# Pair products in spans of 128 rows, with w7 scaled on ScalarE and five tiles formed by one VectorE instruction

## The edit

The pairs are cut anew. A window is a span of 128 consecutive rows of h as the second factor; its five tiles take first factors shifted by 0 to 4 rows. So one second factor, broadcast, serves five tiles, and VectorE forms them in one instruction of 128x640. g is no longer multiplied there: ScalarE multiplies each w7 tile with g in place, once a visit. Pairs that windows don't reach are in two last units, whose factors are loaded apart. There are 71 units: 69 of five tiles of 128 pairs, and two of five smaller tiles; a batch tile takes 355 products instead of 359. 194 visits take 970 scalings. Batch tile 3 is alone for the last 48 windows and the last units. w7 gets five buffers of 750 KB in place of four of 900 KB, a DMA of second factors fills two windows, and the rows that come five times are no longer written. The attention steps on ScalarE are now placed by step of the pair loop. Label spacings are 13 and 20 products instead of 14 and 22, rounded up to whole steps of five products.

```diff
-DG, TP = 5, 125
+DG = 5
+LEFT, PERIOD = 2 * P, 45
+WINDOWS = [(s, DG * (r + 1) + P * s) for r in range(ROUNDS) for s in range(2)]
+WINDOWS += [(2, LEFT + DG * (m + 1)) for m in range(PERIOD // DG)]
+RUN, RIM, ARC = 25, 10, 12
+LAST = [[(0, 140), (0, 145), (0, 150), (1, 91), (1, 103)], [(0, 140), (0, 145), (0, 150), (1, 115), (1, 127)]]
+WN = len(WINDOWS)
-JOIN, ALONE = 34, 38
-VISITS = ([(u, 0, 1) for u in range(JOIN)] + [(u, 0, 2) for u in range(JOIN, HALVES)] + [(u, 1, 3) for u in range(JOIN)]
-          + [(u, 2, 3) for u in range(JOIN, ALONE)] + [(u, 2, 4) for u in range(ALONE, HALVES)]
-          + [(u, 3, 4) for u in range(ALONE)])
-RAWS = 4
-CR = 8
+JOIN, ALONE = 44, 48
+VISITS = ([(u, 0, 1) for u in range(JOIN)] + [(u, 0, 2) for u in range(JOIN, WN)] + alone(0)
+          + [(u, 1, 3) for u in range(JOIN)] + alone(1)
+          + [(u, 2, 3) for u in range(JOIN, ALONE)] + [(u, 2, 4) for u in range(ALONE, WN)] + alone(2)
+          + [(u, 3, 4) for u in range(ALONE)] + alone(3))
+RAWS = 5
+CR = 5
+SR = 3
...
-        x = later(x, 14 if c < 2 * LC else 22) if c % LC else max(later(DONE[t], 18), later(x, 14))
+        x = later(x, 13 if c < 2 * LC else 20) if c % LC else max(later(DONE[t], 18), later(x, 14))
...
-                row, again = DG * (r + 1) + TP * s, HD + DG * DG * (r + 1) + TP * s
-                src = bass.AP(h_rows.tensor, row * B + lo * P, [[B, P], [(again - row) * B, 2], [1, (hi - lo) * P]])
-                sp.dma_start(second[:, v % RAWS, :, 0:(hi - lo) * P], src).then_inc(s_se[v % RAWS], 16)
+                n, w = len(FILLS[f]), (hi - lo) * P
+                if u < WN:
+                    begin = WINDOWS[u][1]
+                    src = [[B, P], [1, w]]
+                    if n == 2:
+                        src[1:1] = [[(WINDOWS[u + 1][1] - begin) * B, 2]]
+                    to = second[:, f % SR, 0:2, 0:w] if n == 2 else second[:, f % SR, 0, 0:w]
+                    sp.dma_start(to, bass.AP(h_rows.tensor, begin * B + lo * P, src)).then_inc(s_se[f % SR], 16)
...
-                dve.scalar_tensor_tensor(chunks(cross[0:TP, x % CR, 0:(hi - lo) * P]), first[0:TP, lo:hi, k, :],
-                                         g[0:TP, TR * r + k:TR * r + k + 1],
-                                         chunks(second[0:TP, v % RAWS, again, 0:(hi - lo) * P]), ALU.mult, ALU.mult)\
-                    .then_inc(s_cr, 1)
+                    by = second[:, f % SR, sub, (t - lo) * P:(t - lo + 1) * P].unsqueeze(1).broadcast_to([P, DG, P])
+                    dve.tensor_tensor(cross[:, x % CR, :, :], first[:, t, DG * s:DG * (s + 1), :], by, ALU.mult)\
+                        .then_inc(s_cr, 1)
...
-                act.dma_start(again[0:at, :, bs], copies(hT[ECH - at:ECH, 2, bs])).then_inc(s_hc[t], 16)
-                act.dma_start(again[at:at + ECH, :, bs], copies(hT[:, 0, bs])).then_inc(s_hc[t], 16)
-                act.dma_start(again[at + ECH:REP, :, bs], copies(hT[0:REP - at - ECH, 1, bs])).then_inc(s_hc[t], 16)
+                act.dma_start(h_rows[E:E + ECH, bs], hT[:, 0, bs]).then_inc(s_hw[t], 16)
+                act.dma_start(h_rows[E + ECH:HD, bs], hT[0:rest, 1, bs]).then_inc(s_hw[t], 16)
+            def scale(v):
+                u = VISITS[v][0]
+                act.wait_ge(s_raw[v % RAWS], 16 * (v // RAWS + 1))
+                for k in range(tiles_of(u)):
+                    tile = raw[0:rows_of(u, k), v % RAWS, k * E:(k + 1) * E]
+                    act.activation(tile, tile, ACT.Copy, scale=g[0:rows_of(u, k), DG * u + k:DG * u + k + 1])\
+                        .then_inc(s_sc, 1)
...
+            LEAD = 2
...
+                if j == 0:
+                    folded()
+                    act.wait_ge(s_g, 1)
+                    for v in range(LEAD):
+                        scale(v)
...
             for x in range(len(TILES)):
+                v, t = TILES[x]
+                if t == VISITS[v][1] and v + LEAD < len(VISITS):
+                    scale(v + LEAD)
+                for step, j, b in SCALAR.get(x, ()):
...
             def multiply(x):
-                if n == 0:
-                    pe.wait_ge(s_raw[v % RAWS], 16 * (v // RAWS + 1))
                 pe.wait_ge(s_cr, x + 1)
-                for t in range(lo, hi):
-                    ins = pe.matmul(acc[:, t, 0:E], cross[0:TP, x % CR, (t - lo) * P:(t - lo + 1) * P],
-                                    raw[0:TP, v % RAWS, n * E:(n + 1) * E], start=False, stop=x == DONE[t],
-                                    skip_group_check=True)
+                for k in range(tiles_of(u)):
+                    if t == lo:
+                        pe.wait_ge(s_sc, SCALED[v] + k + 1)
+                    rows = rows_of(u, k)
+                    ins = pe.matmul(acc[:, t, 0:E], cross[0:rows, x % CR, k, :], raw[0:rows, v % RAWS, k * E:(k + 1) * E],
+                                    start=False, stop=x == DONE[t] and k == tiles_of(u) - 1, skip_group_check=True)
                 ins.then_inc(s_cf, 1)
```

More of the change, by code:

```diff
@@ new lines, with tiles_of @@
+WINDOWS = [(s, DG * (r + 1) + P * s) for r in range(ROUNDS) for s in range(2)]
+WINDOWS += [(2, LEFT + DG * (m + 1)) for m in range(PERIOD // DG)]
+KINDS = 3
+RUN, RIM, ARC = 25, 10, 12
+EDGE = LEFT + P - 2 * PERIOD
+LAST = [[(0, 140), (0, 145), (0, 150), (1, 91), (1, 103)], [(0, 140), (0, 145), (0, 150), (1, 115), (1, 127)]]
+LAST_ROW = [LEFT, LEFT + RUN]
+WN = len(WINDOWS)
+UNITS_OF_W7 = WN + len(LAST)
+HD = 464
+assert LEFT + 2 * RUN - 1 + E // 2 < HD and ROUNDS * DG * 2 == E
+def tiles_of(u):
+    return DG if u < WN else len(LAST[u - WN])
@@ new lines, in rows_of, with alone @@
+def rows_of(u, k):
+    return P if u < WN else (RUN * DG, RIM * ARC)[LAST[u - WN][k][0]]
+JOIN, ALONE = 44, 48
+def alone(t):
+    return [(WN + n, t, t + 1) for n in range(len(LAST))]
+VISITS = ([(u, 0, 1) for u in range(JOIN)] + [(u, 0, 2) for u in range(JOIN, WN)] + alone(0)
+          + [(u, 1, 3) for u in range(JOIN)] + alone(1)
+          + [(u, 2, 3) for u in range(JOIN, ALONE)] + [(u, 2, 4) for u in range(ALONE, WN)] + alone(2)
+          + [(u, 3, 4) for u in range(ALONE)] + alone(3))
@@ new lines @@
+RAWS = 5
+CR = 5
+SR = 3
+TILES = [(v, t) for v, (_, lo, hi) in enumerate(VISITS) for t in range(lo, hi)]
+ENDS = np.cumsum([hi - lo for _, lo, hi in VISITS]).tolist()
+BEGUN = np.concatenate([[0], np.cumsum([tiles_of(VISITS[v][0]) for v, _ in TILES])])
+SCALED = np.concatenate([[0], np.cumsum([tiles_of(u) for u, _, _ in VISITS])]).tolist()
+DONE = [max(x for x, (_, n) in enumerate(TILES) if n == t) for t in range(BT)]
+FILLS, FILL_OF = [], {}
+for v, visit in enumerate(VISITS):
+    u = visit[0]
+    if u % 2 and u < WN and VISITS[v - 1] == (u - 1,) + visit[1:]:
+        FILLS[-1].append(v)
+    else:
+        FILLS.append([v])
+    FILL_OF[v] = (len(FILLS) - 1, len(FILLS[-1]) - 1)
@@ L62, in later, with fill_parts, fill_count, place @@
+def fill_parts(f):
+    return 1 if VISITS[FILLS[f][0]][0] < WN else 2
+def fill_count(f):
+    return 16 * sum(fill_parts(n) for n in range(f % SR, f + 1, SR))
 def later(x, n):
     return int(np.searchsorted(BEGUN, BEGUN[min(x, len(TILES))] + n))
+def place(m):
+    return int(np.searchsorted(BEGUN, m, "right")) - 1
 GB = 64
@@ L85 @@
 ORDER = BIG + tuple(f for f in range(F) if f not in BIG)
[L88 to L96, removed]
-def pair_order():
[L101 to L108, removed]
+def pair_order():
+    p = np.arange(P)
+    row = np.zeros((2, UNITS_OF_W7, DG, P), int)
+    for u in range(UNITS_OF_W7):
+        for k in range(tiles_of(u)):
+            if u < WN:
+                s, begin = WINDOWS[u]
+                row[0, u, k] = k + (P * s + p if s < 2 else LEFT + p % PERIOD)
+                row[1, u, k] = begin + p
+            else:
+                kind, step = LAST[u - WN][k]
+                if kind == 0:
+                    n = LAST_ROW[u - WN] + p // DG
+                    row[0, u, k], row[1, u, k] = n + p % DG, n + step
+                else:
+                    n = EDGE + p // ARC
+                    row[0, u, k], row[1, u, k] = n, n + step + p % ARC
+    i, j = row % E
+    there, seen = np.zeros(i.shape, bool), np.zeros((E, E), bool)
+    for u in range(UNITS_OF_W7):
+        for k in range(tiles_of(u)):
+            for n in range(rows_of(u, k)):
+                lo, hi = sorted((i[u, k, n], j[u, k, n]))
+                there[u, k, n] = lo < hi and not seen[lo, hi]
+                seen[lo, hi] = True
+    assert there.sum() == PAIRS
+    return i, j, there
 def label_slot(c):
@@ L142, in tensor, with scalar, maximum @@
         TENSOR.setdefault(x, []).append(step)
+    def scalar(x, *step):
+        SCALAR.setdefault(x, []).append(step)
+    def maximum(x, j):
+        vector(x, "max", j, 0)
+        scalar(x, "softmax", j, 0)
     def weighed(x, j, b):
@@ L268, in build @@
         ones = sb("ones", [1, P])
+        side = sb("side", [P, 1])
+        wsc = sb("wsc", [P, 2, E + 1])
+        room = sb("room", [P, 10 * P])
```

(119 more changed lines are left out.)

203 lines of the change are left out of this document (86 added, 117 removed).

## The computation

```python
e = stack([tbl_n[ids[:, n]] for n in range(50)], axis=1)        # 512 x 50 x 300
mask = sign(sum(abs(e), axis=2))[..., None]
q1, q2 = attn_pool(e, mask, w1, b1, w2), attn_pool(e, mask, w3, b3, w4)   # softmax over the 50
h = concatenate([q1, q2], axis=1) @ w5 + b5                     # 512 x 300
f6 = h @ w6 + b6
iu, ju = triu_indices(300, k=1)                                 # 44,850 pairs
g = (v @ v.T)[iu, ju]
cross = h[:, iu] * h[:, ju] * g
f7 = cross @ w7 + b7                                            # w7 is 44,850 x 300
out8 = concatenate([f6, f7], axis=1) @ w8 + b8
z = einsum('bu,bku->bk', out8, label_embedding)                 # labels are 512 x 200 x 300
hh = relu(concatenate([z, dense_ctx], axis=1) @ W_top1 + b_top1)
y = relu(hh @ W_top2 + b_top2) @ W_top3
```

## The kernel as it stood

| | |
|---|---|
| time, median of 3 | 1098.95 us (1097.67 to 1100.88) |
| profiled execution, and its span | 1096.29 us, 1094.5 us |
| PE, DVE, ACT, POOL busy | 937.1, 825.0, 190.8, 288.1 us |
| pair products on PE (L969): busy; idle before | 754.9 us; 35.2 us, of it 30.2 for DVE's cross (L642) |
| cross on DVE (L642), 946 instructions | 364.6 us |
| ACT sum of absolute values (L723), each | 424 + 187 ns, 200 of them |
| ACT copy of 128x300 with sum, SBUF to SBUF (L830) | 441 ns |
| DMA moved | 342.07 MB, mean 313 GB/s |
| chain that ended last, from 862.82 us on | DMA second<-h_rows 6%, DMA stream<-in_lab 6%, the rest under 5% each |

### Profiler output for the unedited kernel

One profiled execution on the slowest core, in us unless ns is written; L12 is line 12 of the kernel. 1 busy time (PEld: TensorE's weight loads), 2 busy tenths in 40 slices (PEclk: granted clock), 3 DMA queues, 4 the chain that ended last, 5 costly groups with the idle time before them and its releaser, 6 DMA issues. The chain is left out here.

```text
span 1094.5 us, 12919 instructions
## 1 busy us (share of the span) xinstructions
PE 937.1 (86%) x3730; PEld 683.2 (62%) x3730; DVE 825.0 (75%) x3258; ACT 190.8 (17%) x719; POOL 288.1 (26%) x312
## 2 busy tenths in 40 slices
PE   0575889999999999999999999999999998885212
PEld 0254547677677777777777777677777676653212
DVE  4860998987977444439999954598899688889874
ACT  2533250414514000000000000000000000006543
POOL 7777727556630000000000000000000002224874
PEclk9788899999999999999999999999999999998555
DMA  8645987989855436998999995799999999998993
GB/s 254 223 116 159 311 306 271 313 307 313 316 188 164 143 126 190 413 414 296 404 408 412 417 378 172 244 363 391 356 376 408 399 390 408 407 404 330 426 427 160
DMA packets 102757, 342.07 MB, mean 313 GB/s; under 512 B 10787, under 2 KB 65325, under 8 KB 92446
## 3 DMA queue, kind: packets, MB, share of 16 engines
q1 hardware_dynamic: 88974, 308.45, 73.7%
q0 software_dynamic: 9600, 30.73, 9.3%
q10 hardware_dynamic: 4112, 2.06, 0.7%
HBM read 338.22 MB, written 2.98 MB: 312 GB/s over the span
## 5 line engine op out<-in xcount | busy, mean ns | idle before, releaser
L969 PE MATMUL acc<-raw,cross 125*128 125x300 f32 x2872 | 754.9, 420 | 35.2 <-DVE cross L642 30.2
L969 PEld LDWEIGHTS acc<-raw,cross 125*128 125x128 f32 x2872 | 539.3, 190 | 237.0 <-DVE cross L642 40.5
L642 DVE SCALAR_TENSOR_TENSOR cross<-first,g,second 125x128 f32<-125x128 f32 (+1 forms) x946 | 364.6, 424 | 151.8 <-PE acc L969 112.7
L536 POOL DMA_INDIRECT stream<-in_pair,idx x200 | 203.8, 1019 | 106.9 <-issue 58.2
L551 POOL TENSOR_TENSOR stream<-stream,o 128x300 f32<-128x300 f32 x63 | 50.2, 828 | 661.0 <-DMA stream<-in_lab 654.6
L691 DVE CUSTOM_DVE_ANT_0 stream<-stream,xp 128x300 f32<-128x300 f32 x497 | 196.1, 460 | 8.8 <-DMA stream<-in_lab 8.5
L585 DVE SCALAR_TENSOR_TENSOR junk<-stream,wsc 128x300 f32<-128x300 f32 x400 | 169.2, 465 | 16.4 <-DMA stream<-in_pair,idx 16.4
L928 PE MATMUL xp<-stream,early 128*128 128x301 f32 x400 | 111.7, 429 | 10.1 <-DVE early L617 10.1
L928 PEld LDWEIGHTS xp<-stream,early 128*128 128x128 f32 x400 | 77.8, 195 | 39.1 <-DVE early L617 12.5
L723 ACT ACTIVATE xp<-stream 128x300 f32<-128x300 f32 x200 | 84.8, 424 | 53.3 <-DMA stream<-in_pair,idx 38.2
L812 ACT ACTIVATE f7s<-acc 128x300 f32<-128x300 f32 x4 | 1.7, 421 | 435.3 <-PE acc L969 435.3
(11 more groups left out here) (81 smaller groups left out, 276.1 us busy)
## 6 DMA issues: line engine op xcount, KB each, us to landing
raw<-in_w SPq DMA_DIRECT2D x158, 900.0 KB, 7.4
stream<-in_lab SPq DMA_DIRECT2D x56, 1500.0 KB, 10.9
second<-h_rows SPq DMA_DIRECT2D x82, 256.0 KB, 9.4
early<-in_lab SPq DMA_DIRECT2D x9, 1500.0 KB, 11.7
spare<-in_lab SPq DMA_DIRECT2D x9, 1500.0 KB, 12.1
second<-h_rows SPq DMA_DIRECT2D x76, 128.0 KB, 6.2
raw<-in_lab SPq DMA_DIRECT2D x4, 1500.0 KB, 25.8
stream<-in_pair,idx POOLq DMA_INDIRECT x200, 5.0
```

Source lines behind the costliest of these rows:

```text
L536: pool.indirect_dma_start(stream[:, slot(j, n), 0:E], None, a[f"pair_{n}"], bass.IndirectOffsetOnAxis(idx[:, j * FP + n:j * FP + n + 1], 0))\
L642: dve.scalar_tensor_tensor(chunks(cross[0:TP, x % CR, 0:(hi - lo) * P]), first[0:TP, lo:hi, k, :], g[0:TP, TR * r + k:TR * r + k + 1], chu ...
L969: ins = pe.matmul(acc[:, t, 0:E], cross[0:TP, x % CR, (t - lo) * P:(t - lo + 1) * P], raw[0:TP, v % RAWS, n * E:(n + 1) * E], start=False, ...
```

## A guess before measuring

TensorE was taken to bound the pairs, with DMA full as well in the last pair stage and loads pacing the remaining labels. Terms -8.4 - 6 - 4 + 3.8 = -15 us gave 1084 us, range 1064 to 1105 us.

## Measured

Run time went up by 0.92%.

| | before | after |
|---|---|---|
| time, median | 1098.41 us (4 runs) | 1109.12 us (4 runs, 1105.79 to 1111.77) |
| ratio | | 1.0092, 95% interval 1.0059 to 1.0125 |
| span of the profiled execution | 1094.5 us | 1104.0 us |

The kernel became slower by about 10 us; 1084 us was forecast, and the range ended at 1105 us. First the page of the kernel after: busy time by engine, and the groups that answer to those of before (line, engine, shapes, count | busy, mean ns of one | idle before and what ended it).

What follows compares the result with a forecast made beforehand.

Steps and rivals of the forecast that it cites:

- 16 products fewer, 8.4 us less on the path: While pairs are multiplied, bounded by TensorE: 1,420 products instead of 1,436, 16 x 0.526 = 8.4 us less.
- 0.60 us a product for the last stage by bytes: Last pair stage: a product cost 245 thousand bytes, 0.60 us at 407 GB/s, nearly the same after; DMA hardly gives more.
- VectorE stops being a second limit, second factors come earlier: 6 us: Last pair stage: VectorE, 164 ns a tile against 365, no longer limits; two-window fills ask earlier; together 6 us less.
- The first stages may give 4 us: First stages, which waited for h's copies and for VectorE: 4 us less.
- One label chunk more in the tail, 3.8 us: Label tail: 49 chunks fall among the pairs instead of 50, so 1,500 KB more there, 3.8 us at 407 GB/s.
- The way to slower that was named: First 220 products: ScalarE 181 us against TensorE's 172; with longer tail and nothing from DMA, near 1108 us; slower 0.19.

## Looking back

### Why the prediction was wrong

**The main cause.** The change stalled TensorE where batch tile 0 hands over to batch tile 1, since w7 came late there, and the prediction's sum had no term for this. From 440 to 500 us TensorE was busy 46.4 us with all its work, against 58.7 before: 12.3 us less. Besides, its work right behind the stall took some 3 us longer at half the clock (5.12 us instead of 2.76 for the first five products, 0.88 instead of 0.49 for the transposes). Together that is about 15 us. The label prefetch begins there and fills the DMA engines (401 GB/s from 460 to 480 us). With the first six label loads cut to a tenth, and all else as changed, TensorE was busy 19.4 us from 460 to 480, the stretch from the first label load to the end of batch tile 1 took 12.0 us less (245.8 against 257.8 us) and the kernel took 1098.0 us instead of 1109.1. The kernel before has the same prefetch and no such stall (its products stood at 80 records in each 20 us until 480 us).

**The account by stages.** In the profiled executions the changed kernel is 9.5 us longer. It was 10.7 us ahead at 440 us. From there to the end of batch tile 1 it lost 17.6 us beyond the time of its products, nearly all of it the stall, and 4 us by 8 products more. From there to the end of batch tile 2 it gained 20.9 us; the last stage cost 15.0 us more and the tail 4.5. The last three nearly cancel (398.8 against 400.2 us), so the stall was not won back.

**What turned late loads into the stall.** Three parts of the change add to it. Twenty small loads for the last units go through the sync engine's queue at this place, 7.9 and 18.8 us of issuing; without all 40 of them the kernel took 1098.0 us, a little over half of that gain at this place. ScalarE must have scaled a unit before TensorE may use it, and its copy of the finished accumulator stood behind scalings of units two visits on; with the copy ahead the kernel took 1102.8 us, without scalings 1096.3 us. The gains of the small loads and of the copy's place add up: with the attention batches closer together, which alone made the kernel slower (1117.4 us), both edits on top took 17.0 us off (1100.4 us), and singly, without that, they took off 11.1 and 6.3. All four cannot be added: with the 11.1 us of the label bytes and the 12.8 of the scalings they would be 41 us, more than the whole loss of 17.6 us at this place. A visit of two batch tiles also became shorter, five products a tile instead of six, while a label load still goes out with each, and two visits of one batch tile were put at the hand-over. By the sizes of the loads 0.77 MB of w7, 0.13 of second factors and 1.54 of labels in 10 products (5.05 us) are 483 GB/s, where 1.01 of the DMA share was 417 GB/s in the runs; before it was 2.72 MB in 6.05 us, 450 GB/s. That this is why the burst did no harm before was worked out, not tried.

**"16 products fewer, 8.4 us less on the path."** Wrong as a sum over stages. Up to the end of batch tile 1 there are 8 more products (930 against 922). From there to the end of batch tile 2 there are 45 fewer; TensorE sets the pace there (busy all of 60 us from 720 to 780 us, in both kernels), and 20.9 us were gained. But 21 more fall in the last stage, which DMA sets, and it took 15.0 us longer: 0.62 us for each product, whatever TensorE has to do. Leaving out 48 products of the last stage left the kernel at 1107.9 us; leaving out their w7 bytes too gave 1090.3 us. The prediction had worked out 0.60 us a product for the last stage by bytes and had counted 227 products growing to 250, and then priced only the total, 16 fewer, at TensorE's 0.526. The three stretches together gave 1.9 us (20.9 - 15.0 - 4.0), where 8.4 us for the products and 6 for the last stage were forecast. A limit found for a stage must be applied to every term that falls in it.

**"VectorE stops being a second limit, second factors come earlier: 6 us."** VectorE did fall, from 43.2 to 27.8 of 50 us in the last stage, and gave nothing there: the last stage took 155.4 us for 250 products against 140.4 for 229, 0.62 and 0.61 us each. The prediction's own working by bytes had given 0.60.

**"The first stages may give 4 us."** The size was right only without a part of the change that the prediction left out. At 440 us the changed kernel was 21.5 products, 10.7 us, ahead. But with the attention batches 11 products apart instead of 13, nearly as before, the lead was 9.5 products, 4.8 us. The rest of it came from the wider spacing, which the prediction did not speak of. What share VectorE and h's copies have in the 4.8 us was not tried.

**"One label chunk more in the tail, 3.8 us."** Right within 1 us: from the last product's end to the end of the kernel 105.8 us against 101.3.

**The way to slower that was named.** Its time, 1108 us, was met by luck, its mechanism was not: ScalarE's throughput was to hold back the first 220 products, and the first 440 us went faster instead. The longer tail that it also counted did come. ScalarE's five scalings of a unit take 2.29 us together, 0.46 us each, under TensorE's 0.5. Its place in the order of waits cost, not its rate.

**What the sum left out** was the moment of change between stages. A steady rate for each engine says nothing of the place where a prefetch starts, one-off loads are issued, and an in-order engine has a short step behind a long wait. The prediction looked at none of the three there, though the two kernels show them all.

**From the end of batch tile 1 to the end of the kernel.** In the profiled executions this took 400.2 us before and 398.8 in the changed kernel. With edits ahead of it, it stayed: copy first 400.6, no scalings 399.4, labels small 398.4, denser attention 401.1. With 48 products of the last stage left out it was 399.9. Only where later bytes or loads were taken out is it less: 394.3 without the small loads, 396.2 with those out and the two other edits, and 382.4 without the w7 of those 48 products. For the last stage this shows that bytes set the time. For the 138 us up to the end of batch tile 2 it does not: there TensorE was nearly full (60 of 60 and 60.9 of 63 us) at DMA shares of 0.93 and 0.95, and no run took products out. The Trainium skill, in "DMA: Bandwidth & Descriptors" under "Where 436 GB/s comes from", puts the ceiling of the ports at 435 GB/s; the trace agrees so far, with 425 to 428 GB/s from 1010 to 1080 us, in the label tail, at a DMA share of 1.00 to 1.01. It also says there that for HBM to SBUF the HBM side, about 358 GB/s, binds, which is a stack's rate shared by two cores; here, with one core running, the measurement differs, with 404 to 413 GB/s in every 20 us from 860 to 980 us, and decides.

### What to carry to other kernels

Find for each stage what sets its pace, and value every saving by the stage in which it falls: 24 us of products saved in a stage bound by DMA were worth 1.2 us, 18.0 us of bytes saved there 17.6. Count how many products a change moves into such a stage, and not only how many it saves. Before splitting work so that another engine must touch a buffer ahead of its consumer, look at what that engine has behind it in order, at the places where loads are late; a copy of 0.4 us held TensorE for 10.8. Keep one-off loads out of the queue that feeds the main loop. Starting a prefetch at a pace that leaves the running loads their share would follow from this too; here that was not tried.

### What was not expected of the hardware

Issuing costs grow when the DMA engines are full: ten loads of 60 to 63 KB took 7.86 us of the sync engine's queue at 439 us, with the DMA share at 0.75 and less; the next ten took 18.82 us in the burst, at 0.99, and 9.23 us with small label loads. And the stall lowers TensorE's clock: in windows of all of its work (us, busy of PE, PEld, DVE, ACT, POOL, PEclk, DMA share, GB/s) the granted clock of the kernel after is 0.80 in the 5 us in which TensorE stops, 0.50, the 1.2 GHz level, in the next 10, though work begins again at 471.06 us, and back at 1.00, 2.4 GHz, from 480 us:

```profile
460.00:465.00 5.00, 0.23 (x1) 0.00 (x0) 0.00 (x0) 2.29 (x5) 0.00 (x0) 0.80 1.01 420
465.00:470.00 5.00, 0.00 (x0) 0.00 (x0) 0.00 (x0) 1.58 (x4) 0.00 (x0) 0.50 1.04 425
470.00:475.00 5.00, 3.94 (x10) 2.93 (x11) 0.00 (x0) 2.70 (x7) 0.00 (x0) 0.50 1.02 428
475.00:480.00 5.00, 5.00 (x16) 2.98 (x16) 0.00 (x0) 1.08 (x3) 0.00 (x0) 0.84 0.91 328
480.00:485.00 5.00, 5.00 (x22) 3.75 (x21) 4.15 (x19) 2.29 (x5) 0.00 (x0) 1.00 0.72 203
```

So the five products of one unit behind the stall (the ten records from 471.73 us) took 5.12 us, where ten records from 457.46 us, before the stall, took 2.76 us.
